# A LoRA down-A product split over two column tiles of TensorE

## The diff under test

`add_blk` keeps only two quarters, high and low, so that a weight tile is 128x64. Each part of h takes two matmuls as before, but the high half of h writes partitions 0 to 63 of `za_ps` and the low half partitions 64 to 127. ScalarE copies the lower 64 partitions to SBUF (`zd_low`), VectorE adds the two (`zd_sum`) and masks 64 partitions. ScalarE writes the rounded result in two steps, the second into the last quarter of `zds`. VectorE's pick of the down-A rows has one copy per slot instead of two.

```diff
--- before.py
+++ after.py
@@ -145,7 +145,7 @@
 
         x0 = sb("x0", [P, GRP, T])
         agu_blk = sb("agu_blk", [P, KT, 4, SLOTS, RANK], f16)
-        add_blk = sb("add_blk", [P, MF, 4, SLOTS, RANK], f16)
+        add_blk = sb("add_blk", [P, MF, 2, SLOTS, RANK], f16)
         bgu_got = sb("bgu_got", [P, 2, FF])
         bd_got = sb("bd_got", [P, T])
         bgu_blk = sb("bgu_blk", [P, 2, MF, P], f16)
@@ -168,7 +168,9 @@
         table_warm = sb("table_warm", [P, 1])
         hf = sb("hf", [P, 2, BLK])
         hs = sb("hs", [P, 2, MF, BLK], f16)
-        zdf = sb("zdf", [P, BLK])
+        zdf = sb("zdf", [2 * Q, BLK])
+        zd_low = sb("zd_low", [2 * Q, BLK])
+        zd_sum = sb("zd_sum", [2 * Q, BLK])
         zds = sb("zds", [P, BLK], f16)
         x3f = sb("x3f", [P, KT, BLK])
         x3s = sb("x3s", [P, 2, KT, BLK], f16)
@@ -212,6 +214,7 @@
         zf_done, zhi_done, zlo_done = sem("zf_done"), sem("zhi_done"), sem("zlo_done")
         silu_done, hf_done, hhi_done, hlo_done = sem("silu_done"), sem("hf_done"), sem("hhi_done"), sem("hlo_done")
         zdf_done, zdhi_done, zdlo_done = sem("zdf_done"), sem("zdhi_done"), sem("zdlo_done")
+        zdlow_done, zdsum_done = sem("zd_of_h_lo_copied"), sem("zd_halves_added")
         x3f_done, x3hi_done, x3lo_done = sem("x3f_done"), sem("x3hi_done"), sem("x3lo_done")
         z3f_done, z3hi_done, z3lo_done = sem("z3f_done"), sem("z3hi_done"), sem("z3lo_done")
         y_done = sem("y_done")
@@ -531,12 +534,13 @@
                     mix1(j + 1)
                 if first:
                     pe.wait_ge(s_lo_pool, 1)
-                pe.wait_ge(s_dblk, 4 * (j + 1))
+                pe.wait_ge(s_dblk, 2 * (j + 1))
                 for m in range(MF):
                     pe.wait_ge(hlo_done, 8 * j + m + 1)
                     for h in range(2):
-                        last = nc.tensor.matmul(za_ps[:], add_blk[:, m].rearrange("p q s r -> p (q s r)"),
-                                                hs[:, h, m], start=m + h == 0, stop=m + h == MF)
+                        last = nc.tensor.matmul(za_ps[h * 2 * Q:(h + 1) * 2 * Q],
+                                                add_blk[:, m].rearrange("p q s r -> p (q s r)"),
+                                                hs[:, h, m], start=m == 0, stop=m == MF - 1)
                 last.then_inc(pe_zd, 1)
                 if last_block:
                     pe.wait_ge(y_done, 2 * j)
@@ -548,6 +552,7 @@
                         three(pair_ps[c][:], wdd[:, 0, m, cut], wdd[:, 1, m, cut], hs[:, 0, m], hs[:, 1, m],
                               m == 0, False)
                     if c == 0:
+                        pe.wait_ge(zdhi_done, 2 * (j + 1))
                         pe.wait_ge(zdlo_done, j + 1)
                         pe.wait_ge(s_bdlo, j + 1)
                     nc.tensor.matmul(pair_ps[c][:], bd_blk[:, cut], zds[:], start=False, stop=True
@@ -682,8 +687,11 @@
                 h_hi(j, MF - 1)
                 if not last_block:
                     x2_hi(j + 1)
+                act.wait_ge(pe_zd, j + 1)
+                half(zd_low[:], za_ps[2 * Q:4 * Q]).then_inc(zdlow_done, 1)
                 act.wait_ge(zdf_done, j + 1)
-                half(zds[:], zdf[:]).then_inc(zdhi_done, 1)
+                half(zds[0:2 * Q], zdf[:]).then_inc(zdhi_done, 1)
+                half(zds[3 * Q:4 * Q], zdf[0:Q]).then_inc(zdhi_done, 1)
                 if not last_block:
                     b_hi(j + 1)
                 for c in range(KT):
@@ -724,7 +732,8 @@
 
             def by_batch(ap, b):
 
-                return ap[:, bass.ds(b * BPB, BPB)].unsqueeze(2).to_broadcast([P, BPB, C])
+                part = ap[:, bass.ds(b * BPB, BPB)]
+                return part.unsqueeze(2).to_broadcast([part.shape[0], BPB, C])
 
             def tokens(ap):
                 return ap.rearrange("p (b c) -> p b c", c=C)
@@ -836,9 +845,7 @@
                                               src.rearrange("p n k u h r -> p (n k u h) r")).then_inc(done, 1)
                     else:
                         src = src.rearrange("p n m h r -> p (n m) h r")
-                        nc.vector.tensor_copy(blk[:, :, 0:2, s, :], src).then_inc(done, 1)
-                        nc.vector.tensor_copy(blk[:, :, 2:4, s, :], src[:, :, 0:1, :].to_broadcast([P, MF, 2, RANK])
-                                              ).then_inc(done, 1)
+                        nc.vector.tensor_copy(blk[:, :, :, s, :], src).then_inc(done, 1)
 
             def h_lo(j, m):
                 dve.wait_ge(hhi_done, 8 * j + m + 1)
@@ -909,12 +916,14 @@
                     link(nc.vector.scalar_tensor_tensor(mask3[:], rel[:], float(RANK), ge0[:],
                                                         ALU.is_lt, ALU.mult))
                     link(tsc(mask3s[:], mask3[:], scol[:, 0:1], None, ALU.mult))
-                dve.wait_ge(pe_zd, j + 1)
+                dve.wait_ge(zdlow_done, j + 1)
                 after(dve, zdlo_done, j)
-                nc.vector.tensor_tensor(tokens(zdf[:]), tokens(za_ps[:]), by_batch(mask2, j), ALU.mult
+                nc.vector.tensor_tensor(zd_sum[:], za_ps[0:2 * Q], zd_low[:], ALU.add).then_inc(zdsum_done, 1)
+                dve.wait_ge(zdsum_done, j + 1)
+                nc.vector.tensor_tensor(tokens(zdf[:]), tokens(zd_sum[:]), by_batch(mask2[0:2 * Q], j), ALU.mult
                                         ).then_inc(zdf_done, 1)
-                dve.wait_ge(zdhi_done, j + 1)
-                lo(zds[2 * Q:3 * Q], zdf[2 * Q:3 * Q], zds[2 * Q:3 * Q]).then_inc(zdlo_done, 1)
+                dve.wait_ge(zdhi_done, 2 * j + 1)
+                lo(zds[2 * Q:3 * Q], zdf[0:Q], zds[0:Q]).then_inc(zdlo_done, 1)
                 if not last_block:
                     pick(ad, agu, agu_blk, s_ablk)
                     pick(ad, add, add_blk, s_dblk)
```

## The program it belongs to

```python
w = L0_weights[i0];  x = x + einsum('bct,bcd->bdt', x, w)
w = L1_weights[i1];  x = x + einsum('bct,bcd->bdt', x, w) + bias[i1][:, :, None]
# lora(x, W, A, B) = x @ W + (x @ A[i1]) @ B[i1], W 256x1024 or 1024x256, rank 16, 8 adapters
gate = lora(x, Wg, Ag, Bg);  up = lora(x, Wu, Au, Bu)
h = silu(gate) * up
x = x + lora(h, Wd, Ad, Bd)
x = x + (x @ W3.T + scal[i3] * ((x @ A3[i3].T) @ B3[i3].T))
```

## The kernel as it stood

| engine | busy us | share |
|---|---|---|
| PE (TensorE matmul) | 398.9 | 88% |
| DVE (VectorE) | 318.8 | 71% |
| ACT (ScalarE) | 195.1 | 43% |
| POOL (GpSimd) | 160.7 | 36% |

### One profiled run, no edit

How to read it: one execution, slowest core, us unless ns; L and a number is a source line. 1 busy time by engine, 2 the same in 40 slices (tenths; PEclk the granted TensorE clock), 3 DMA queues, 4 the chain that set the end, 5 groups by cost and what they waited for, 6 DMA issues and landing times.

```text
span 451.5 us, 6306 instructions
## 1 busy us (share of the span) xinstructions
PE 398.9 (88%) x2122; PEld 201.3 (45%) x2122; DVE 318.8 (71%) x651; ACT 195.1 (43%) x295; POOL 160.7 (36%) x175
## 2 busy tenths in 40 slices
PE   0048559899999999999999999999999999999993
PEld 0014234434554446544654465445554465446442
DVE  6787989986769666975688577767697569753521
ACT  0193416353443464345445345544434644453311
POOL 3375921374005630365016700661056303400402
PEclk9986959899999999999999999999999999999998
DMA  7840100031003110221004100411031102200101
GB/s 192 242 143 18 35 1 1 1 110 47 1 2 116 39 48 0 62 90 52 0 0 151 41 12 0 139 28 36 0 116 39 48 0 56 95 1 0 48 0 46
DMA packets 17299, 23.22 MB, mean 51 GB/s; under 512 B 10056, under 2 KB 12360, under 8 KB 17160
## 3 DMA queue, kind: packets, MB, share of 16 engines
q0 software_dynamic: 6688, 18.10, 12.9%
q1 hardware_dynamic: 1816, 3.54, 2.2%
q10 hardware_dynamic: 8784, 1.44, 1.9%
HBM read 18.88 MB, written 4.19 MB: 51 GB/s over the span
## 4 chain that ended last, share of the span: by engine, by line
PE 67%; DVE 18%; issue 5%; ACTq 4%; ACT 2%; DVEq 1%; POOL 1%
PE bank L394 19%; PE bank L396 19%; PE bank L395 19%; PE bank L538 3%; PE bank L492 3%; DVE diag L736 2%; ACTq L593 2%; DVE hf L862 2%; PE bank L494 2%; DVE hs L722 2%; DVE bgu_blk L723 2%; PE bank L477 1%; DVE diag L722 1%; DVE x2f L782 1%; DVE wgu L723 1%
## 5 line engine op out<-in xcount | busy, mean ns | idle before, releaser
L394 PE MATMUL bank<-x2s,wgu 128*128 128x512 f16 x256 | 97.4, 380 | 2.3 <-DVE hf L862 2.0
L396 PE MATMUL bank<-x2s,wgu 128*128 128x512 f16 x256 | 97.3, 380 | 0.0
L395 PE MATMUL bank<-x2s,wgu 128*128 128x512 f16 x256 | 97.3, 380 | 0.0
L663 ACT ACTIVATE silu<-bank 128x512 f32<-128x512 f32 x64 | 38.1, 595 | 114.5 <-PE bank L492 114.4
L862 DVE SCALAR_TENSOR_TENSOR hf<-bank,silu 128x512 f32<-128x512 f32 x64 | 44.1, 690 | 42.2 <-ACT silu L663 31.9
L366 POOL COPY rows_b_blk<-rows_b 128x1 uint32 (+1 forms) x7 | 3.9, 551 | 148.9 <-issue 148.9
L338 POOL DMA_INDIRECT out_x<-y,rows_out x31 | 31.3, 1009 | 57.4 <-ACT y L585 43.9
L394 PE MATMUL bank<-hs,wdd 128*128 128x512 f16 x128 | 48.6, 380 | 1.1 <-DVE x2f L782 0.9
L395 PE MATMUL bank<-hs,wdd 128*128 128x512 f16 x128 | 48.5, 379 | 0.0
L396 PE MATMUL bank<-hs,wdd 128*128 128x512 f16 x128 | 48.5, 379 | 0.0
L585 ACT ACTIVATE hs<-hf 128x512 f16<-128x512 f32 x64 | 39.9, 624 | 15.0 <-DVE hf L862 14.4
(11 more groups left out here) (200 smaller groups left out, 718.6 us busy)
## 6 DMA issues: line engine op xcount, KB each, us to landing
wgu_raw<-in_L_cond_Wg SPq DMA_DIRECT2D x2, 512.0 KB, 7.0
wgu_raw<-in_L_cond_Wu SPq DMA_DIRECT2D x2, 512.0 KB, 10.9
wd_raw<-in_L_cond_Wd SPq DMA_DIRECT2D x1, 1024.0 KB, 12.7
ad_raw<-in_L_cond_Ad ACTq DMA_DIRECT2D x1, 512.0 KB, 17.5
out_x<-y,rows_out POOLq DMA_INDIRECT x31, 2.4
got<-in_L_cond_weights,rows_blk POOLq DMA_INDIRECT x28, 2.4
x<-in_x,rows_blk POOLq DMA_INDIRECT x28, 2.8
y<-in_L_cond_W ACTq DMA_DIRECT2D x1, 256.0 KB, 5.4
```

The lines of the kernel that those rows point to most:

```text
L394: nc.tensor.matmul(ps, whi, vhi, start=start, stop=False)
L395: nc.tensor.matmul(ps, wlo, vhi, start=False, stop=False)
L396: return nc.tensor.matmul(ps, whi, vlo, start=False, stop=stop)
L663: nc.scalar.activation(silu[:, m % 2], gate_ps[m % 2][:], ACT.Silu, scale=INV).then_inc(silu_done, 1)
```

## On the chip

New time over old: 1.0092, so slower.

The changed kernel took 456.62 us (median of 4 runs, 454.62 to 456.91), the kernel before 451.78 us in the same comparison (451.01 to 453.71). The ratio is 1.0092, with a 95% interval of 1.0057 to 1.0127: slower by 2.6 to 5.7 us. The profiled execution has a span of 454.9 us, 451.5 before.

What follows compares the result with a forecast made beforehand. It took x2f to bound the dense down product, and a chain without slack from ScalarE's B rows to TensorE's L492 to pass on delays: 7 x 0.6 = +4.2 us, less 0.3, giving 455.7 us, range 453.2 to 458.2.

Steps and rivals of the forecast that it cites:

- added steps ahead of the gate/up B rows: Between h's product and ScalarE's B rows: sum about 0.7 us, second zds write 0.63 us, less 0.94 us gather wait.
- the shorter product gives next to nothing: Before the dense down product: 1.7 us saved per block (13.8 us in eight) only becomes TensorE waiting for x2f.
- The last block's gain: In the last block, which has no wait for x2f, perhaps 0.3 us comes back.
- The delay per block change: ScalarE's gate/up B rows start 0.4 us later in the profiled block, about 0.6 us elsewhere; 7 x 0.6 = +4.2 us.
- dropping two of the four copies in VectorE's pick of the down-A rows gives nothing: In VectorE's pick: the two dropped copies stand in front of a wait for ScalarE and give nothing.
- What the tiles would save if something waited for them: In h's product with the down-A rows: side-by-side column tiles save 8 x 0.216 = 1.7 us per block.
- The strongest way to the other side: x2f earlier or zds steps within the gather's slack: half of 13.8 us comes through, 445 us; faster given 0.07.

## Review

### Why the prediction was right

The forecast was 455.7 us, slower, because of added steps ahead of the gate/up B rows, and no gain from the halved product. It came out at 456.62 us, for that reason; the loss was 4.84 us, where 3.9 us were forecast.

**The main cause.** Between TensorE's product of h with the picked down-A rows and ScalarE's split of the next block's gate/up B rows stand now three steps more: a copy of 0.59 us (hidden behind VectorE's x2 work), a sum of 0.67 us on VectorE and a second write of 0.64 us on ScalarE. In six of the seven block changes ScalarE had waited 0.63 to 0.94 us for the gather of those B rows, in the first one not at all. What exceeds that wait delays the split, VectorE's low part, x3, the masked z and at last TensorE's matmul of `zg` with `bgu_blk`. TensorE's wait there grew from 2.2 to 7.1 us in all. With those steps alone, on the kernel before with its full-width product, the time was 456.7 us against 452.32 us; with the tiles alone (the two halves of the product not added) it was 451.27 us; and with the changed kernel's second write moved from ScalarE to VectorE it was 452.53 us.

**That the shorter product gives next to nothing** held. VectorE's x2f lets the dense down product start, and in the kernel before it was ready (190.70 us) just when the product's last matmul was through (190.71 us). After the change TensorE waits 0.80 us for it in the same block, after 0.38 us for the last part of h. Over the execution these two waits grew from 1.0 to 10.0 us, beside 9.7 us less of busy time. The forecast had named only x2f; the last two of the eight parts of h come too late as well. The Trainium skill, TensorEngine Tiling (Array Packing), section Performance Considerations, warns that tiling speeds up TensorE but not the evacuation of PSUM. The trace agrees: 5.6 us of the waits are for x2f, which reads its banks out of PSUM, and the 0.67 us sum that brings the two halves together is a step of the same kind.

**The last block's gain**, where no x2f follows, was put at 0.3 us and was 0.36 us: from the last `zu` matmul to the dense down product it went from 427.91 - 424.24 = 3.67 us to 431.33 - 428.02 = 3.31 us. There TensorE waited 0.38 us and 0.39 us for the last two parts of h.

**The delay per block change**, put at 0.4 us in the block at 190 us, was 0.46 us (a wait of 0.43 us that became 0.89 us). Its sum, put at 4.2 us for seven changes, was 7.1 - 2.2 = 4.9 us. What was undersized is the first block change, counted at the others' 0.6 us: its wait went from 0.6 to 1.7 us, 1.1 us more, as ScalarE had no wait for the gather there. With only the second write added to the kernel before, that one place already went from 0.6 to 1.4 us. Counted with it, the delay can be worked out. The addition takes 193.56 - 192.86 = 0.70 us up to the start of the masked product, and the second write 1.28 - 0.63 = 0.65 us. Together they are 1.35 us, seven times, and less the 4.6 us that ScalarE had waited this gives 4.85 us. The forecast had also left out a new wait of 0.2 us, in the first block change, of the matmul that takes `zds` from ScalarE. Then 4.9 + 0.2 - 0.36 = 4.7 us stand against 456.62 - 451.78 = 4.84 us measured. The two profiled executions are only 3.4 us apart, as the one after came 1.1 us earlier out of its start; from the first `zg` matmul on they differ by 4.5 us.

**That dropping two of the four copies in VectorE's pick of the down-A rows gives nothing** held: VectorE's wait for ScalarE's B rows, behind them, was 10.2 us, and 7.8 us with the copies kept beside all the added steps.

**What the tiles would save if something waited for them**, put at 0.216 us a part, was right: six pairs ran in 1.49 us, one every 0.22 us, where two full-width matmuls took 0.43 us. Nothing on TensorE's way used it: the time went into its waits for VectorE.

**The strongest way to the other side**, 445 us because x2f comes earlier or the added steps fit into the gather's wait, did not open. With the tiles alone the ratio was 0.9975 (0.9955 to 0.9994), a gain of 0.3 to 2.0 us. VectorE worked from 182 to 191 us without a wait in the profile after the change and began x2f (190.12 us) as its own last parts of h were being finished (188.74 + 1.47 = 190.21 us). An earlier end of TensorE's product does not bring it forward.

### What to carry to other kernels

Before shortening a stage on the busiest engine, look at what else releases the stage behind it: here that was another engine's x2f, ready within 0.01 us of the product's end, and 9.7 us less of work became waiting. Steps added on the other engines are free up to the wait that follows them and cost in full beyond it. So add them all up, block by block, against the wait of that block, and look at the first block by itself: here it had none. One step of 0.64 us changed the time by less than the noise, and both together cost 4.4 us. Where such a step can run on an engine that is waiting anyway, putting it there gives the loss back (456.62 to 452.53 us).

### What the runs showed of the hardware

- Two matmuls of 128x64 weights into the two halves of one PSUM bank's partitions ran fully in parallel: 0.41 us for a pair alone, 0.379 us for one of full width, and in a row one pair every 0.22 us ((1.49 - 0.38) / 5), where full-width matmuls started every 0.216 us. That is twice the rate. The Trainium skill, TensorEngine Tiling (Array Packing), section Tiling Modes, says that different tiles can load weights and multiply in parallel; the trace agrees. The row of 14 matmuls in 1.98 us is slower on average because its seventh pair waited for h.
- The step from 128x128 to 128x64 tiles was small: the first tiled matmul began 0.15 us after the last full-width one of 128 columns (187.75 to 187.90 us), where it had been 0.05 us before (187.04 to 187.09 us). The Trainium skill, TensorEngine Tiling (Array Packing), section Tiling Modes, says that a change of the tiling mode drains TensorE; here that would be about 0.1 us a switch, and no time was lost by it, as the waits for h and x2f stand behind it.
- Fewer partitions did not make the steps shorter: the masked product took 0.68 us for 64 partitions and for 128, and ScalarE's part of `zds` about 0.63 us for 128, for 64 and for 32. Splitting a write by partitions therefore doubled its time, to 1.28 us.
- TensorE's added waits left its clock alone: from 90 to 430 us, with all seven block changes, its granted clock was 1.00, the 2.4 GHz level, with 336.3 us of busy time before and with 322.7 us after. It was lower in parts of the start, from 86 to 90 us for instance 0.57 before and 0.76 after.
